# A branch hint for TensorE, one phase ahead of each compare-and-branch

## The chip, the cores and the metric

The kernel runs on one core of a Trainium2 chip. The metric is the device time of one execution in microseconds (us); a profiled execution also has a span, from its first recorded instruction to its last.

## The reference

The program is two gated layers over `x` (4 batches of 256 tokens by 128 channels) with a context `ctx_512` (4 by 1601 by 64). Layer 0 has causal self-attention plus cross-attention (16 heads of 8) and a mixture of 8 experts with grouped top-2 routing. Layer 1 has cross-attention and another mixture of 8 experts (GELU) with a shared expert.

```python
x = x + tanh(g_xattn[0]) * xattn0(layernorm(x), ctx_512)      # causal self + cross, 16 heads of 8
x = x + tanh(g_ffn[0])   * experts0(layernorm(x))             # 8 experts, top 2, SiLU
x = x + tanh(g_xattn[1]) * xattn1(layernorm(x), ctx_512)      # cross
x = x + tanh(g_ffn[1])   * experts1(layernorm(x)) 
# every attention: softmax(q @ k.T / sqrt(8)) @ v, per head
```

The softmax subtracts something from the scores before `exp`. What is subtracted does not change its result, only whether `exp` overflows.

## The kernel before

The work is cut into eight phases (`PHASES`), one per layer and batch. Two batches are under way at a time, so that while one phase's attention runs, the side work of the other batch (layer norm, projections, experts, and the preparation of the next phase's queries and keys) is slipped between its steps. `phase_slots()` writes this order out by hand. The five engines run through it, each with its own list of instructions, and meet at semaphores.

An attention step is: TensorE writes scores for 128 keys and 8 pairs of heads and tokens into PSUM (`score_cycle`, L1302, tile `score_ps`), ScalarE takes `exp` (L753, tile `probs`), TensorE multiplies with the values (`value_cycle`, L1335, tile `acc`). TensorE also does the side work (mostly L1390, tile `spare`). Two of these steps may be in flight.

Ahead of each phase the kernel chooses what to subtract in that phase's softmax. VectorE and TensorE work out a cheap bound per head (`bound`, `count`) and leave one number in `flag`. If it is 0, the bound is good enough. If it is 1, the exact maxima are needed, and a long piece of code computes all scores once more. TensorE's part of this choice is `exact_max`: it loads `flag` into a register (L1343) and branches (L1346). The long piece stands in the program right where it would be used, so that with `flag` 0 TensorE jumps over it, to two semaphore increments and on to the next phase slots. With these inputs all nine branches jump; no matmul of the long piece (L1364, L1371) is in the trace. VectorE has a branch of its own at the same nine places (`choose_shift`, L982).

There are nine branches on TensorE: two in the prologue (self, then cross attention of phase 0) and one in each of the phases 0 to 6, for the phase that follows. The branches are numbered here in order of time, first to ninth. The third, sixth and seventh prepare a phase of layer 0, whose long piece covers self and cross attention; the others cover one of the two.

About the time of each such branch, SyncE moves the next phase's keys into place: `place_keys` (L539) issues three DMA transfers of 800.5 KB each (`ko<-kp_cross`).

Of the kernel before, what the change touches and what calls it, by code (L numbers as in the profile page):

```python
# [14 lines left out]
P = 128  # L15
B, T, C = 4, 256, 128
TT = T // P
S, CC = 1601, 64
H, D = 16, 8
TILES_32, SLOTS = 4, 4  # L20
KT = -(-S // P)
LAST = S - (KT - 1) * P
CHUNK = 512
# [28 lines left out]
SLAB = 2 * CHUNK  # L52
# [4 lines left out]
SELF, CROSS = range(2)  # L57
# [10 lines left out]
PHASES = 2 * B  # L68
# [40 lines left out]
PLACE_K = 16 * len(K_PART)  # L109
PLACE_Q = 16 * len(Q_PART)  # L110
# [124 lines left out]
SLABS = (H * TT, H * TT * 2)  # L235
# [21 lines left out]
def flamingo(nc, x, ctx_512, g_xattn, g_ffn, Wk, bk, Wq, bq, Wv, bv, Wck, bck, Wcq, bcq, Wcv, bcv, Wp, bp,  # L257
             gate_w, w13, w2, W1q, b1q, W1k, b1k, W1v, b1v, W1o, b1o,
             gate1, Wf1, bf1, Wf2, bf2, Ws1, bs1, Ws2, bs2, route_scale, out):
    with ExitStack() as ctx:  # L260
# [10 lines left out]
        ident = sb("ident", [P, P])  # L271
        ident_bf = sb("ident_bf", [P, P], BF16)
        later_bf = sb("later_bf", [P, PAIR, P], BF16)
# [70 lines left out]
        shift = [qf[a][0:H, :] for a in (SELF, CROSS)]  # L344
        shift_tile = sb("shift_parts", [48, 2, T], F32R)
        shift_parts = [shift_tile[32 * a:32 * a + H] for a in (SELF, CROSS)]
        row_max = sb("row_max", [P, TT, H])
# [54 lines left out]
        q_placed = [sem("q_placed_self"), sem("q_placed_cross")]  # L402
        k_placed = [sem("k_placed_self"), sem("k_placed_cross")]
# [5 lines left out]
        slab_scored = sem("slab_scored")  # L409
        slab_reduced = sem("slab_reduced")  # L410
        max_ready = sem("max_ready")
        max_turned = sem("max_turned")
        max_taken = sem("max_taken")
        scores_ready = sem("scores_ready")
        probs_ready = sem("probs_ready")
# [43 lines left out]
        def wait_positive(eng, semaphore, value):  # L459
            if value > 0:  # L460
                eng.wait_ge(semaphore, value)
# [23 lines left out]
        def operands(F, a):  # L485

            return (k_self, q_self, v_self) if a == SELF else (k_cross[F % LANES], q_cross[F % LANES], v_cross[F % LANES])
# [11 lines left out]
        def slab(m):  # L499
            return score_ps[:, SLAB * (m % 2):SLAB * (m % 2) + SLAB]  # L500
# [12 lines left out]
        def job_number(F, a):  # L513

            return sum(a in calls_of(G) for G in range(F))
# [205 lines left out]
        def phase_slots():  # L721

            for step in FIRST:
                yield None, PROLOGUE, step
            for F in range(PHASES):
                for n, steps in enumerate(side_slots(F)):
                    yield FIRST_UNIT[F] + n, F, None
                    for counted, step in steps:
                        yield None, counted, step

            for u in range(2 * len(CYCLES), 2 * len(CYCLES) + 2 * LAG):
                yield u, EPILOGUE, None
            for step in side_steps(EPILOGUE):
                yield None, EPILOGUE, step
# [548 lines left out]
        def _(pe):  # L1283
# [53 lines left out]
                                       stop=(kt == TILES[a] - 1), skip_group_check=True)  # L1337
                mm.then_inc(probs_used, 1)

            def exact_max(F, i, last):  # L1340

                spare_read(pe, (F, "count", i))
                general = pe.value_load(flag[:], min_val=0, max_val=1)  # L1343
                calls = shift_calls(F, i)
                done, n = slabs_before(F, i), len(jobs_before(F, i))
                with pe.If(general == 1):  # L1346
                    wait_positive(pe, probs_ready, last)
                    m, k = done, n
                    for a in calls:
                        k_op, q_op, _ = operands(F + 1, a)  # L1350
                        pe.wait_ge(q_placed[a], PLACE_Q * (job_number(F + 1, a) + 1))
                        pe.wait_ge(k_placed[a], PLACE_K * (job_number(F + 1, a) + 1))
                        per = SLABS[a] // (H * TT)
                        for h in range(H):
                            r, j = divmod(h, SLOTS)
                            rows = slice(32 * r, 32 * r + 32)
                            for t in range(TT):
                                for part in range(per):
                                    if m - done >= 2:
                                        pe.wait_ge(slab_reduced, m - 1)  # L1360
                                    ps = slab(m)
                                    q = q_op[rows, j, t * P:t * P + P]
                                    if a == SELF:
                                        pe.matmul(ps[:, 0:P * (t + 1)], q, k_op[rows, j, 0:P * (t + 1)],  # L1364
                                                  start=True, stop=False, skip_group_check=True)
                                        mm = pe.matmul(ps[:, P * t:P * (t + 1)], later_bf[:, 0, :], ident_bf[:],
                                                       start=False, stop=True, skip_group_check=True)
                                    else:
                                        for c0 in range(part * SLAB, min((part + 1) * SLAB, S), CHUNK):
                                            c1 = min(c0 + CHUNK, S + S % 2)  # L1370
                                            mm = pe.matmul(ps[:, c0 - part * SLAB:c1 - part * SLAB], q,  # L1371
                                                           k_op[rows, j, c0:c1], start=True, stop=True,
                                                           skip_group_check=True)
                                    mm.then_inc(slab_scored, 1)
                                    m += 1
                        pe.wait_ge(max_ready, k + 1)
                        for t in range(TT):
                            mm = pe.transpose(slab(0)[0:H, t * P:t * P + P], row_max[:, t, :], ident[:])
                        mm.then_inc(max_turned, 1)
                        k += 1  # L1380
                        pe.wait_ge(max_taken, k)
                with pe.Else():
                    pe.sem_inc(slab_scored, sum(SLABS[a] for a in calls))
                    pe.sem_inc(max_turned, len(calls))

            def columns(out, w, x, start=True, stop=True):

# [14 lines left out]
                    mm = columns(ps[:, at + t * n:at + t * n + n], xT[:, t * P:t * P + P], w[:])  # L1402
                return mm

            def side(F, name, last):
                kind, i = name
                use = (F,) + name
                lane = (F + 1) % LANES
                if kind == "shift":
                    exact_max(F, i, last)  # L1410
                if kind not in SPARE_KINDS:
                    return

# [45 lines left out]
                ps = spare_take(pe, use)  # L1459

                if kind == "biases":
                    mm = pe.transpose(ps[:, 0:6], qk_b_rows, ident[0:6, 0:6])
                elif kind == "turn" and i < W13_TURNS + W2_TURNS:
                    for n in range(4):
                        mm = columns(ps[:, n * P:n * P + P], raw[:, i % RAW_SLOTS, n, :], ident[:])
                elif kind == "turn":
                    pe.transpose(ps[:, 0:8], late_b_rows, ident[0:8, 0:8])
                    mm = pe.transpose(ps[:, 8:8 + E], gate_rows, ident[0:E, 0:E])
                elif kind == "ctxT":
                    for n, (kt, rows) in enumerate(turned_pairs(i)):  # L1470
                        src = cx[0:rows, kt:min(kt + 2, KT), :].rearrange("p t c -> p (t c)")
                        mm = columns(ps[0:src.shape[1], n * P:n * P + rows], src, ident[0:rows, 0:rows])
                elif kind == "keys":
                    c0, c1 = context_chunks()[i]
                    c1 += (c1 - c0) % 2
                    for n in range(2):
                        mm = pe.matmul(ps[:, 0:c1 - c0], ck_w[layer_of(F + 1)][:, n, :], cxT[lane][:, c0:c1],  # L1477
                                       start=(n == 0), stop=(n == 1))
                elif kind == "values":
                    for n, (kt, rows) in enumerate(value_tiles(i)):  # L1480
                        mm = columns(ps[0:rows, n * C:n * C + C], cxT[lane][:, kt * P:kt * P + rows].bitcast(F32),
                                     cv_w[layer_of(F + 1)][:])
                elif kind in ("xT_attn", "xT_ffn"):
                    mm = turn(xn, ps)
                elif kind == "qk_self":
                    columns(ps[:, 0:T], qk_w["q"][:], xT[:])
                    mm = columns(ps[:, T:2 * T], qk_w["k"][:], xT[:])
                elif kind == "v_self":
                    if F == PROLOGUE:
                        pe.wait_ge(loaded_cross, 16 * CROSS_LOADS)  # L1490
                    mm = by_token(ps, 0, v_w)
                elif kind == "q_cross":
                    mm = columns(ps[:, 0:T], qk_w["cq" if layer_of(F + 1) == 0 else "q1"][:], xT[:])
                elif kind == "bound":
                    pe.matmul(ps[0:48, 0:T], bounds[:, 0, :], q_sign[:, 0, :], start=True, stop=False)
                    mm = pe.matmul(ps[0:48, 0:T], bounds[:, 1, :], q_sign[:, 1, :], start=False, stop=True)
                elif kind == "count":
                    calls = shift_calls(F, i)
                    for a in calls:
                        mm = pe.matmul(ps[0:1, 0:1], safe[32:48, a:a + 1], ones[32:48, :],  # L1500
                                       start=(a == calls[0]), stop=(a == calls[-1]))
                elif kind == "project":
                    for t in range(TT):
                        mm = columns(ps[:, t * C:t * C + C], yT[:, t * P:t * P + P], wp_sb[layer_of(F - 1)][:])
                elif kind == "router0":
                    mm = by_token(ps, 0, router_w[0])
                elif kind in ("gate", "up"):
                    for n in range(2):
                        mm = columns(ps[:, n * T:n * T + T], w13T[:, 4 * i + 2 * (kind == "up") + n, :], xT[:])
# [5 lines left out]
                elif kind == "hidden":  # L1515
# [5 lines left out]
                    else:  # L1521
                        columns(ps[0:HID, 0:T], ws1[:], xT[:])
                        mm = by_token(ps, T, router_w[1])
# [16 lines left out]
                spare_done(mm, use)  # L1540

            scored = 0
            for u, F, name in phase_slots():
                if name:
                    side(F, name, scored)
                else:
                    if u % 2 == 0 and u < 2 * len(CYCLES):
                        score_cycle(u // 2)
                        scored = u + 2
                    if u % 2 and u // 2 >= LAG:  # L1550
                        value_cycle(u // 2 - LAG)
# [27 lines left out]
```

## Time and profile before

| | |
|---|---|
| median of 3 runs | 700.17 us (699.22 to 702.66) |
| the profiled execution | 702.53 us |
| its span | 700.7 us |
| TensorE matmuls (PE) | busy 564.9 us, 81% |
| ScalarE (ACT) | busy 505.4 us, 72% |
| VectorE (DVE) | busy 337.3 us, 48% |
| mean granted TensorE clock | 0.936 of full |

Busy shares are means over eight phases. What one place is worth is read from the rows of that place: which engine stood still there, and what it stood still for. "issue" as the cause of a wait means that the engine waited for nothing that the profile shows.

### The profile page before, as it was taken

How to read it: one execution, taken by the hardware profiler on the slowest of the kernel's cores; microseconds unless marked ns; L12 is line 12 of the kernel's file. 1: busy time of each engine (PE TensorE's matmuls, PEld its weight loads, DVE VectorE, ACT ScalarE, POOL GpSimd, SP SyncE). 2: the span in 40 equal slices, each digit the busy share in tenths (PEclk: the TensorE clock that was granted, in tenths of full speed). 3: DMA queues.
4: the chain of work that ended last, by engine and by line, in shares of the span. 5: the costliest groups of instructions: out<-in, count | busy, mean ns of one | idle time of the engine just before them, and what ended most of it. 6: DMA issues, size and time to landing. Idle time of an engine off the chain costs nothing. (4 is left out here: it accounts for less than half of the span.)

```text
span 700.7 us, 24052 instructions
## 1 busy us (share of the span) xinstructions
PE 564.9 (81%) x10635; PEld 319.6 (46%) x10635; DVE 337.3 (48%) x1034; ACT 505.4 (72%) x613; POOL 11.5 (2%) x32
## 2 busy tenths in 40 slices
PE   3669895889979898798677877888987989878756
PEld 2447552455534454344343444455543555334334
DVE  6551461466514865346615473158641675213243
ACT  2348796876789568888756987776687855999842
POOL 3000000000000000000000000000000000000000
PEclk9589998999999999899989999999999999999886
DMA  5374114002220041120400204000400004100000
GB/s 170 94 248 124 48 58 147 2 2 79 67 65 3 2 144 35 25 84 2 144 22 7 79 3 146 11 3 2 143 32 5 2 3 143 34 2 2 2 10 8
DMA packets 30204, 38.61 MB, mean 55 GB/s; under 512 B 10408, under 2 KB 26374, under 8 KB 30086
## 3 DMA queue, kind: packets, MB, share of 16 engines
q1 hardware_dynamic: 29510, 35.30, 15.4%
q8 instruction: 94, 1.54, 1.0%
q0 software_dynamic: 576, 1.57, 0.7%
q14 instruction: 24, 0.20, 0.1%
HBM read 6.77 MB, written 0.52 MB: 10 GB/s over the span
## 5 line engine op out<-in xcount | busy, mean ns | idle before, releaser
L753 ACT ACTIVATE probs<-score_ps 128x1536 f32<-128x1536 f32 (+1 forms) x448 | 432.0, 1010 | 119.7 <-PE score_ps L1302 101.9
L1335 PE MATMUL acc<-probs,vo 128*9 128x256 f32 (+1 forms) x3328 | 228.9, 392 | 21.7 <-issue 13.9
L1302 PE MATMUL score_ps<-qo,ko 32*128 32x256 f32 (+1 forms) x1664 | 108.3, 335 | 49.0 <-ACT probs L753 40.8
L1335 PEld LDWEIGHTS acc<-probs,vo 128*9 128x9 f32 (+1 forms) x3328 | 81.6, 92 | 100.8 <-issue 26.8
L1302 PEld LDWEIGHTS score_ps<-qo,ko 32*128 32x128 f32 (+1 forms) x1664 | 64.0, 186 | 124.6 <-ACT probs L753 88.7
L1390 PE MATMUL spare<-xT,w13T 128*32 128x256 f32 x1024 | 68.0, 383 | 10.6 <-DVE hidT L1222 5.5
L1016 DVE STREAM_TRANSPOSE turned<-acc 128x512 f32<-128x512 f32 x24 | 17.2, 716 | 102.0 <-PE acc L1335 97.4
L1390 PEld LDWEIGHTS spare<-xT,w13T 128*32 128x32 f32 x1024 | 29.1, 110 | 37.1 <-DVE hidT L1222 13.1
L1390 PE MATMUL spare<-w2T,hidT 128*32 128x128 f32 x1024 | 34.2, 274 | 3.6 <-DVE hidT L1228 3.6
L820 ACT ACTIVATE qp_self<-spare 128x512 f32<-128x512 f32 x32 | 19.0, 595 | 21.2 <-PE spare L1390 20.7
L1222 DVE SCALAR_TENSOR_TENSOR hidT<-qp_self,spare 128x512 f32<-128x512 f32 x32 | 22.0, 687 | 23.5 <-ACT qp_self L820 22.4
L1390 PEld LDWEIGHTS spare<-w2T,hidT 128*32 128x32 f32 x1024 | 27.7, 110 | 10.3 <-DVE hidT L1228 5.9
L1390 PE MATMUL spare<-w_cv,cxT 128*32 128x128 f32 (+1 forms) x816 | 31.0, 291 | 1.6 <-ACT vo L803 1.6
L1228 DVE SCALAR_TENSOR_TENSOR hidT<-hidT,spare 128x512 f32<-128x512 f32 x32 | 22.0, 688 | 20.7 <-PE spare L1390 20.0
L1390 PEld LDWEIGHTS spare<-w_cv,cxT 128*32 128x32 f32 (+1 forms) x816 | 24.8, 117 | 7.2 <-ACT vo L803 1.8
L793 ACT ACTIVATE kf<-spare,qk_b 128x512 f32<-128x512 f32 (+1 forms) x32 | 18.7, 601 | 8.3 <-PE spare L1477 8.2
L1477 PE MATMUL spare<-cxT,w_ck 128*128 128x512 f32 (+1 forms) x64 | 20.7, 424 | 2.6 <-DVE w_ck L1129 2.0
L1170 DVE TENSOR_TENSOR cxT<-spare,cxT 64x512 fp32r<-64x512 f32 (+2 forms) x20 | 9.8, 488 | 25.6 <-ACT cxT L783 25.0
L1390 PE MATMUL spare<-ident,xn 128*32 128x128 f32 x256 | 11.9, 311 | 12.3 <-DVE xn L898 10.4
L803 ACT ACTIVATE vo<-spare 128x512 f32<-128x512 f32 (+1 forms) x32 | 16.6, 519 | 4.1 <-PE spare L1390 3.9
L1100 DVE SCALAR_TENSOR_TENSOR y<-spare,combine,y 128x128 f32<-128x128 f32 x56 | 17.0, 345 | 4.9 <-PE spare L1390 4.8
L1390 PE MATMUL spare<-ident,raw 128*32 128x128 f32 x384 | 15.0, 298 | 2.7 <-issue 2.0
(191 smaller groups left out, 526.1 us busy)
## 6 DMA issues: line engine op xcount, KB each, us to landing
ko<-kp_cross SPq DMA_DIRECT2D x26, 800.5 KB, 5.8
raw<-in_L_ffn_w_weight SPq DMA_DIRECT2D x12, 256.0 KB, 3.1
qo<-qp_cross SPq DMA_DIRECT2D x24, 128.0 KB, 2.1
cx<-in_ctx SPq DMA_DIRECT2D x4, 384.0 KB
qo_self<-qp_self SPq DMA_DIRECT2D x12, 128.0 KB, 2.3
ko_self<-kp_self POOLq DMA_DIRECT2D x12, 128.0 KB, 2.8
qo<-zeros SPq DMA_DIRECT2D x8, 128.0 KB, 3.3
xs<-in_x SPq DMA_DIRECT2D x4, 128.0 KB, 2.6
```

Of the source, the lines that this page charges most:

```text
L753: act.activation(dst, src, ACT.Exp, scale=SCALE).then_inc(probs_ready, 1)
L793: spare_free(act.activation(kf[:, c0:c1], ps[:, 0:c1 - c0], ACT.Identity, bias=qk_b[:, bias:bias + 1]), use)
L803: spare_free(act.activation(v_cross[lane][0:rows, k0:k0 + n, :, 0:D], ps[0:rows, 0:n * C].rearrange("p (t h d) -> p t h d", t=n, h=H), ACT ...
L820: act.activation(gate_tanh, ps[:], ACT.Tanh, scale=0.5).then_inc(tanh_ready, 1)
L1016: dve.transpose(turned[:].rearrange("p n b w -> p (n b w)"), acc[:]).then_inc(acc_read, 1)
L1100: ins = dve.scalar_tensor_tensor(ffn[lane][:, t, :], src, combine[:, t, e:e + 1], ffn[lane][:, t, :], ALU.mult, ALU.add)
L1222: spare_free(dve.scalar_tensor_tensor(hidT[:, i % 2, :, :].rearrange("p c t -> p (c t)"), gate_tanh, 1.0, ps[:], ALU.add, ALU.mult), use)
L1228: spare_free(dve.scalar_tensor_tensor(hid, hid, 0.5, ps[:], ALU.mult, ALU.mult), use)
L1302: mm = pe.matmul(score_ps[0:keys, at:at + nq], k_op[rows, PAIR * g + n, kt * P:kt * P + keys], q_op[rows, PAIR * g + n, q0:T], start=(n == ...
L1335: mm = pe.matmul(acc[32 * i:32 * i + D + 1, T * n + q0:T * n + T], v_op[0:keys, kt, h, :], probs[0:keys, k % PROBS, at:at + nq], start=(kt ...
L1390: mm = pe.matmul(out[c:d], w[:, c:d], x, start=start, stop=stop, skip_group_check=True)
L1477: mm = pe.matmul(ps[:, 0:c1 - c0], ck_w[layer_of(F + 1)][:, n, :], cxT[lane][:, c0:c1], start=(n == 0), stop=(n == 1))
```

## The change

The `If`/`Else` of TensorE is written out as a compare-and-branch with three named blocks: `pe_max_*` (the long piece, in the same place), `pe_bound_*` (the two increments) and `pe_on_*` (what follows). The branch now tests for 0 and takes the jump then; before it tested for 1. Each branch gets a hint, an instruction that names the branch and says that it will probably be taken. The first hint stands at the start of TensorE's program. Each other one stands at the head of the block that the preceding branch jumps to, that is one whole phase ahead of its branch. The long piece's instructions are the same.

```diff
-                with pe.If(general == 1):
-                    wait_positive(pe, probs_ready, last)
...
-                with pe.Else():
-                    pe.sem_inc(slab_scored, sum(SLABS[a] for a in calls))
-                    pe.sem_inc(max_turned, len(calls))
+                here = nc.cur_bb
+                pe.br_eq(general, 0, f"pe_bound_{F + 1}_{i}", f"pe_max_{F + 1}_{i}").branch_hint(hint)
+                nc.switch_bb(f"pe_max_{F + 1}_{i}", parent=here)
+                wait_positive(pe, probs_ready, last)
...
+                pe.br(f"pe_on_{F + 1}_{i}")
+                nc.switch_bb(f"pe_bound_{F + 1}_{i}", parent=here)
+                pe.sem_inc(slab_scored, sum(SLABS[a] for a in calls))
+                pe.sem_inc(max_turned, len(calls))
+                pe.br(f"pe_on_{F + 1}_{i}")
+                nc.switch_bb(f"pe_on_{F + 1}_{i}", parent=here)
...
             scored = 0
+            hint = pe.mark_branch_hint_location()
             for u, F, name in phase_slots():
                 if name:
-                    side(F, name, scored)
+                    side(F, name, scored, hint)
+                    if name[0] == "shift" and F < PHASES - 2:
+                        hint = pe.mark_branch_hint_location()
```

On TensorE, at the end of the second long piece, where the second branch lands, the program before has these rows (`score_ps<-ident,row_max` is the last work of the long piece; `ko_self`, `qo_self` are phase 0's keys and queries):

```order
L1371 MATMUL score_ps<-ko,qo 128x66
L1378 MATMUL score_ps<-ident,row_max 16x128 x2
L1346 UNCONDITIONAL_BRANCH
L1382 UNCONDITIONAL_BRANCH
L1302 MATMUL score_ps<-qo_self,ko_self 128x128 x8
L1312 MATMUL score_ps<-later_bf,ident_bf 32x256 x16
```

The changed program has the hint for the third branch there:

```order
L1373 MATMUL score_ps<-ko,qo 128x66
L1380 MATMUL score_ps<-ident,row_max 16x128 x2
L1384 UNCONDITIONAL_BRANCH
L1388 UNCONDITIONAL_BRANCH
L1553 BRANCH_PREFETCH_HINT
L1302 MATMUL score_ps<-qo_self,ko_self 128x128 x8
L1312 MATMUL score_ps<-later_bf,ident_bf 32x256 x16
```

One row is new, ahead of the first matmul of the landing place. At the third branch itself, still on TensorE, the changed program reads as follows, and the program before has the same rows under its own line numbers (`safe` and `flag` belong to the choice, L1366 and L1368 to the long piece):

```order
L1302 MATMUL score_ps<-qo,ko 128x256 x8
L1505 MATMUL spare<-ones,safe 1x1 x2
L1335 MATMUL acc<-probs,vo 9x256 x8
L1302 MATMUL score_ps<-qo,ko 128x256 x8
L1335 MATMUL acc<-probs,vo 9x256 x8
L1343 TENSOR_LOAD flag
L1343 ISA x2
L1347 COMPARE_AND_BRANCH
L1366 MATMUL score_ps<-ko_self,qo_self 128x128
L1368 MATMUL score_ps<-ident_bf,later_bf 128x128
```

Nothing moved here. The programs of the other four engines are the same as before.

## Rows read from the trace of the kernel before

**Rows 1.** The page's first part: span, and each engine's busy time.
```profile
span 700.7 us, 24052 instructions
PE 564.9 (81%) x10635; PEld 319.6 (46%) x10635; DVE 337.3 (48%) x1034; ACT 505.4 (72%) x613; POOL 11.5 (2%) x32
```

**Rows 2.** TensorE's waits: line, cause, us in total, times, longest us.
```profile
PE score_ps L1302 <- ACT probs L753: 45.3, 83, 4.5
PE acc L1335 <- issue: 13.9, 6, 5.7
PE score_ps L1302 <- issue: 7.6, 2, 6.0
```

**Rows 3.** Branch line L1346, stretch by stretch: count, ns min/median/max, first and last start (us).
```profile
L1346 PEldq COMPARE_BRANCH  x2: 251/346/441, 27.9 to 41.3; - x2
L1346 PEldq COMPARE_BRANCH  x1: 5250/5250/5250, 110.1 to 110.1; - x1
L1346 PEldq COMPARE_BRANCH  x1: 1107/1107/1107, 200.1 to 200.1; - x1
L1346 PEldq COMPARE_BRANCH  x1: 317/317/317, 278.4 to 278.4; - x1
L1346 PEldq COMPARE_BRANCH  x1: 5172/5172/5172, 346.9 to 346.9; - x1
L1346 PEldq COMPARE_BRANCH  x1: 3545/3545/3545, 434.1 to 434.1; - x1
L1346 PEldq COMPARE_BRANCH  x2: 339/382/426, 525.0 to 605.6; - x2
```

**Rows 4.** Timeline of TensorE's matmuls, 106 to 124: start, us, what [idle before].
```profile
108.58 1.05 PE L1335 MATMUL acc<-probs,vo 128*9 128x256 f32 x16
115.62 0.80 PE L1302 MATMUL score_ps<-qo,ko 32*128 32x256 f32 x8 [6.00 <-issue]
116.36 1.90 PE L1335 MATMUL acc<-probs,vo 128*9 128x256 f32 x16
118.18 0.80 PE L1302 MATMUL score_ps<-qo,ko 32*128 32x256 f32 x8
120.53 0.50 PE L1302 MATMUL score_ps<-qo,ko 32*128 32x256 f32 x8
122.58 0.46 PE L1302 MATMUL score_ps<-qo,ko 32*65 32x256 f32 x8 [0.52 <-ACT probs L753]
```

**Rows 5.** Busy time by stretch, with granted clock (PEclk) and DMA share.
```profile
110.00:115.60 5.60, 0.00 (x0) 0.01 (x1) 0.20 (x1) 0.58 (x2) 0.00 (x0) 0.78 0.50 164
115.60:118.20 2.60, 2.58 (x28) 0.99 (x28) 0.00 (x0) 1.74 (x2) 0.00 (x0) 0.50 0.03 6
```

**Rows 6.** DMA queues, whole run: packets, MB, share of 16 engines' time.
```profile
q8 instruction: 94, 1.54, 1.0%
```

**Rows 7.** DMA queues, 100 to 113 us.
```profile
q1 hardware_dynamic: 462, 2.48, 53.6%
q8 instruction: 1, 0.02, 0.6%
```

**Rows 8.** DMA queues, 113 to 115 us.
```profile
q8 instruction: 1, 0.02, 3.0%
```

**Rows 9.** DMA queues, 334 to 347.8 us.
```profile
q1 hardware_dynamic: 430, 2.46, 49.8%
```

**Rows 10.** DMA queues, 347.8 to 352.4 us.
```profile
q8 instruction: 2, 0.03, 5.4%
```

**Rows 11.** DMA queues, 420 to 430.9 us; it has no row of q8.
```profile
q1 hardware_dynamic: 431, 2.46, 63.2%
```

**Rows 12.** DMA queues, 435 to 437 us.
```profile
q8 instruction: 1, 0.02, 3.6%
```

**Rows 13.** Timeline of TensorE's matmuls, 277 to 282 and 520 to 532 us.
```profile
279.06 1.05 PE L1335 MATMUL acc<-probs,vo 128*9 128x256 f32 x16 [0.82 <-issue]
...
528.87 0.59 PE L1335 MATMUL acc<-probs,vo 128*9 128x256 f32 x2 [2.08 <-issue]
```

More of the change, by code:

```diff
@@ L1338, in value_cycle, with exact_max @@
                 mm.then_inc(probs_used, 1)
-            def exact_max(F, i, last):
+            def exact_max(F, i, last, hint):
                 spare_read(pe, (F, "count", i))
@@ L1345, in exact_max @@
                 done, n = slabs_before(F, i), len(jobs_before(F, i))
-                with pe.If(general == 1):
-                    wait_positive(pe, probs_ready, last)
[L1348 to L1376, printed above, removed]
-                        for t in range(TT):
[L1378 to L1381, printed above, removed]
@@ L1382, in exact_max @@
-                with pe.Else():
-                    pe.sem_inc(slab_scored, sum(SLABS[a] for a in calls))
-                    pe.sem_inc(max_turned, len(calls))
+                here = nc.cur_bb
+                pe.br_eq(general, 0, f"pe_bound_{F + 1}_{i}", f"pe_max_{F + 1}_{i}").branch_hint(hint)
+                nc.switch_bb(f"pe_max_{F + 1}_{i}", parent=here)
+                wait_positive(pe, probs_ready, last)
+                m, k = done, n
+                for a in calls:
+                    k_op, q_op, _ = operands(F + 1, a)
+                    pe.wait_ge(q_placed[a], PLACE_Q * (job_number(F + 1, a) + 1))
+                    pe.wait_ge(k_placed[a], PLACE_K * (job_number(F + 1, a) + 1))
+                    per = SLABS[a] // (H * TT)
+                    for h in range(H):
+                        r, j = divmod(h, SLOTS)
+                        rows = slice(32 * r, 32 * r + 32)
+                        for t in range(TT):
+                            for part in range(per):
+                                if m - done >= 2:
+                                    pe.wait_ge(slab_reduced, m - 1)
+                                ps = slab(m)
+                                q = q_op[rows, j, t * P:t * P + P]
+                                if a == SELF:
+                                    pe.matmul(ps[:, 0:P * (t + 1)], q, k_op[rows, j, 0:P * (t + 1)],
+                                              start=True, stop=False, skip_group_check=True)
+                                    mm = pe.matmul(ps[:, P * t:P * (t + 1)], later_bf[:, 0, :], ident_bf[:],
+                                                   start=False, stop=True, skip_group_check=True)
+                                else:
+                                    for c0 in range(part * SLAB, min((part + 1) * SLAB, S), CHUNK):
+                                        c1 = min(c0 + CHUNK, S + S % 2)
+                                        mm = pe.matmul(ps[:, c0 - part * SLAB:c1 - part * SLAB], q,
+                                                       k_op[rows, j, c0:c1], start=True, stop=True,
+                                                       skip_group_check=True)
+                                mm.then_inc(slab_scored, 1)
+                                m += 1
+                    pe.wait_ge(max_ready, k + 1)
+                    for t in range(TT):
+                        mm = pe.transpose(slab(0)[0:H, t * P:t * P + P], row_max[:, t, :], ident[:])
+                    mm.then_inc(max_turned, 1)
+                    k += 1
+                    pe.wait_ge(max_taken, k)
@@ L1403, in by_token, with side @@
                 return mm
-            def side(F, name, last):
+            def side(F, name, last, hint):
                 kind, i = name
@@ L1409, in side @@
                 if kind == "shift":
-                    exact_max(F, i, last)
+                    exact_max(F, i, last, hint)
                 if kind not in SPARE_KINDS:
```

## The prediction

> **What bounds the kernel now.** I read the page's first part, then the list of waits, then the lines of the branch, then the timeline and the DMA queues around the long branches.
>
> The page's first part gives no engine the whole span: TensorE's matmuls fill 81% of it and ScalarE 72% [rows 1]. The two run as a pair: ScalarE waits for scores, TensorE for `exp`. The list of waits shows that most of TensorE's time lost on ScalarE is in 83 short waits (45.3 us). Eight waits have another look: 13.9 + 7.6 us with the cause "issue", up to 6.0 us each [rows 2]. In those TensorE had no instruction to run.
>
> The branch's own rows say where [rows 3]. Nine branches, all jumping: five take 0.25 to 0.44 us, the fourth 1.11, and the third, sixth and seventh 5.25, 5.17 and 3.55 us. The timeline around the third shows the cost: the matmuls at 108.58 end at 109.63, the next begin at 115.62 [rows 4]. From 110 to 115.6 TensorE does nothing and ScalarE works 0.58 us [rows 5], so nothing hides this stall.
>
> Why only three are long shows in the queue that carries instructions. It moved 94 packets, 1.54 MB, so 16 KB each [rows 6]. Counting TensorE's program in order (a weight load and a matmul per product, twice over where the operands are fp32, as the timeline's x16 for 8 program rows shows) gives 24,272 instructions with the jumped pieces, so 258 per packet: I take 256. Counting packets from 0, the branches stand and land so: first 0.97 to 1.51, second 3.27 to 4.32, third 13.70 to 15.28, fourth 27.04 to 28.08, fifth 38.51 to 39.55, sixth 47.63 to 49.21, seventh 59.06 to 60.64, eighth 72.85 to 73.89, ninth 84.32 to 85.36. So the third and sixth jump over a whole packet; the others land in the packet that follows. My reading is that while TensorE works in one packet, only the next one in order is fetched. The long jumps then ask for a packet that nobody has asked for; the fourth and seventh stand at the very start of a packet, when the next one has only just been asked for.
>
> The fetch is also late. From 100 to 113 us the queue moved one instruction packet, while the data queue kept the DMA engines 53.6% busy with the next phase's keys [rows 7]; the packet that the third branch waits for comes after 113.0 [rows 8], some 3 us after the branch began, when the keys have moved. Around the sixth, the keys fill the engines again up to 347.8 [rows 9]; then two instruction packets come together [rows 10]: the 48th, asked for on entering the 47th, and the 49th, asked for by the branch. Before the seventh, no packet comes from 420 to 430.9, again under the keys [rows 11]; the one for its landing comes after 435 [rows 12].
>
> **The change part by part.**
>
> *The long piece and the new polarity* cost nothing: the long piece is in the same place and not run, and a jump was taken at all nine branches before. Program positions shift by at most 9 instructions, under 0.04 of a packet, so no branch or landing changes its packet.
>
> *What a hint does* no row shows. The bounds: nothing; or the whole excess of the long branches. I take the mechanism that fits a hint which names its branch from afar: it is kept, and when TensorE enters the packet that holds the branch, the landing packet is fetched in place of the next in order. For all but the third and sixth that is the same packet at the same time, so they keep their durations.
>
> *Third branch.* Packet 13 is entered at about 101 us: that is where the single instruction packet of [rows 7] lies, well ahead of the keys. Fetching packet 15 there instead of 14 has it ready 8 us before the branch. The branch falls from 5.25 to the 0.34 us of the middle short one [rows 3]: 4.9 us. The clock adds something: after the stall the granted clock is 0.50, the lower of its two levels, from 115.6 to 118.2 [rows 5], and two matmul groups run long. Score groups start 2.56 and 2.35 us apart, then 2.05 [rows 4]: 0.5 + 0.3 = 0.8 us lost. Together 5.7 us (4.9 if the clock falls anyway).
>
> *Sixth branch.* Packet 47 is entered under the keys, so whichever packet is asked for there comes after 347.8. What the hint saves is the one that comes first: the two took 5.4% of 16 engines over 4.6 us, 4.0 us of packet time. Begun together and moved one behind the other they take t and 2t, so t is 1.3 us. The branch falls from 5.17 to about 3.8 us: 1.3 us. Bounds: nothing, or 4.8 us (5.17 - 0.34) plus the clock.
>
> *Seventh branch.* The packet it lands in is the next in order anyway. 0 us; bounds 0 and 3.2.
>
> *The hints themselves.* Eight stand at a landing, where TensorE's queue is empty, so each delays the first matmul. Such an instruction is not in the trace; bounds 0 and the shortest branch, 0.25 us [rows 3]. I take 0.12 us, the middle, as it fetches nothing itself: 8 x 0.12 = 1.0 us (0 to 2.0). The trace's landings leave 0.82 us idle even after a short branch [rows 13], with nothing but issue to wait for, so I hide none of it. The one at the start hides under TensorE's wait for the constants.
>
> A rule of the Trainium skill ("Advanced Engine Details and Errata", section Control Flow Timing) puts a compare-and-branch at about 108 ns. The trace disagrees on this engine: the shortest is 251 ns. By the rule the third branch would give 5.1 us instead of 4.9.
>
> *What is late next.* Packet 16 is asked for at the landing, now near 110.4 and under the keys, and so comes at about 113 like the one before and is usable by 115.4. The landing at 15.28 leaves 0.72 of a packet to run; before, that took from 115.6 to about 123. It will not be waited for. VectorE and the DMA queues are ahead of TensorE there, so the time saved is kept: everything after meets at semaphores and moves as one.
>
> *Sum.* -5.7 - 1.3 + 1.0 = -6.0 us. Against the profiled execution: 702.5 - 6.0 = 696.5 us. That one lies 2.4 us above the median of the runs, 700.2; so the median becomes **694 us**. Its own range: 4.9 + 0 - 2.0 = 2.9 us saved at least, 5.7 + 1.3 = 7.0 at most, so 693 to 697.5.
>
> **The rivals.**
>
> *All three stalls go.* The landing packet is fetched as soon as the hint is met and is still there a phase later. Then the sixth gives 4.8 + 0.8 and the seventh 3.2 + 0.8 as well: 700.2 - 5.7 - 5.6 - 4.0 + 1.0 = 686 us. For it: the hint stands early enough to be ahead of every key transfer. Against it: from the third branch on, 2,000 to 3,100 instructions, 8 to 12 packets, pass between hint and branch.
> The Trainium skill ("Runtime: NRT & Kernel Launch", section Instruction fetch mechanics) gives TensorE's instruction memory as 2048 instructions, refilled in blocks of 256, with a window of two pages that a taken branch must hit or else wait for a fetch. The packets of 16 KB agree, and so does the third branch. By the memory's size eight packets could be kept, by the window two; either way a packet fetched at the hint is pushed out first, which speaks against this rival and leaves its time as it is.
>
> *Nothing happens.* The hint is dropped, or too far away to be of use. 700.2 plus 0 to 2.0: 701 us. For it: no row shows a hint at work, and a fetch asked for under the keys is late whoever asks.
>
> *Slower.* The hint fetches at once, in place of the next packet in order, and the landing packet is gone again at the branch. Then after each of the eight hints TensorE runs dry at the end of the packet it landed in. The trace has the price of that: after the eighth branch, which lands 0.11 before its packet's end, TensorE waits 2.08 us at 528.87 [rows 13]. 8 x 2.1 + 1.0 = 18 us: 718 us. It decides if a hint acts when it is met and not when its branch comes near. Against it: a fetch to be used at once would not need to name the branch.
>
> *Given back.* The third's 5.7 us is partly lost to a later wait, as on packet 16 or on a transfer under way: half of it kept gives 700.2 - 2.9 - 0.7 + 1.0 = 697.6 us. Against it: nothing else is late from 105 to 124 us.
>
> **How the numbers follow.** Forecast 0.45, all three 0.15, nothing 0.22, slower 0.12, given back 0.06. The predicted time is that of the likeliest, 694 us. The range 685 to 702 us holds all but the slower case and part of the case of all three, some 0.19. A measurement here tells 0.5% (3.5 us) from no change, so the lines are at 696.7 and 703.7 us. Faster: the forecast and all three, 0.60. The same: nothing and given back, 0.28. Slower: 0.12.
>
> **What would show it.** In the changed profile the third branch should take 0.25 to 0.45 us, with about 1 us of idle time before its next matmul and the full clock after it; the sixth about 3.8 us; the seventh still about 3.5; the six others unchanged. The instruction queue should move 92 packets, as the 14th and 48th (counted from 0) are left out; 94 would say that they are fetched as well. TensorE's waits on issue should fall from 21.5 to about 16 us. It is wrong if the third branch stays above 5 us (nothing happens), if the seventh falls under 1 us (all three), or if waits of 2 us on issue appear within a packet's length of each hint (slower).

## The result, and the profile after

The changed kernel takes 695.4 us (median of 16 runs, 692.88 to 699.2) against 700.31 us of the kernel before (median of 16, 699.22 to 703.25): a ratio of **0.9927** (95%: 0.991 to 0.9943), or 5.1 us less (4.0 to 6.3). The forecast was 694 us, 6.0 us less. Ratios are of fast executions; one slow execution of the fifth experiment (703.76 us) is left out of its ratio.

The profiled execution took 694.61 us against 702.53, 7.9 us less. The two single executions lie on different sides of their medians (0.8 us below and 2.2 above), so their spans overstate the gain by some 3 us; what the traces are good for is the place of the gain. The page's first part and the queue of instructions, after:

```profile
span 692.9 us, 24061 instructions
PE 560.8 (81%) x10635; PEld 316.1 (46%) x10635; DVE 337.4 (49%) x1034; ACT 505.3 (73%) x613; POOL 11.6 (2%) x32
...
q8 instruction: 92, 1.51, 0.9%
```

The work is the same [rows 1]: as many matmuls, ScalarE as long. Two packets of instructions fewer were moved than before [rows 6]. The nine branches after, and the hints (count, ns min/median/max, first and last start in us):

```profile
L1347 PEldq COMPARE_BRANCH  x1: 256/256/256, 27.9 to 27.9; - x1
L1347 PEldq COMPARE_BRANCH  x1: 1411/1411/1411, 45.7 to 45.7; - x1
L1347 PEldq COMPARE_BRANCH  x1: 336/336/336, 109.9 to 109.9; - x1
L1347 PEldq COMPARE_BRANCH  x1: 679/679/679, 194.3 to 194.3; - x1
L1347 PEldq COMPARE_BRANCH  x1: 336/336/336, 271.5 to 271.5; - x1
L1347 PEldq COMPARE_BRANCH  x1: 3167/3167/3167, 339.3 to 339.3; - x1
L1347 PEldq COMPARE_BRANCH  x1: 3619/3619/3619, 425.3 to 425.3; - x1
L1347 PEldq COMPARE_BRANCH  x1: 366/366/366, 516.8 to 516.8; - x1
L1347 PEldq COMPARE_BRANCH  x1: 439/439/439, 597.5 to 597.5; - x1
L1553 PEldq BRANCH_PREFETCH_HINT  x8: 31/36/41, 28.6 to 517.5; - x8
```

Against [rows 3] the third fell from 5.25 to 0.34 us and the sixth from 5.17 to 3.17; the seventh stayed. The second rose from 0.44 to 1.41, which was not foreseen. (The ninth hint, at the program's start, is not in the rows.)

The starts of the branches date the gain. The second starts 4.4 us later than before, but the third starts at 109.9 where it started at 110.1: the kernel before has two waits between them, 2.0 us on issue and 1.5 us for keys, that this trace does not have. From the third to the sixth it was 236.8 us and is now 229.4, 7.4 less. From the sixth to the seventh it was 87.2 and is 86.0, 1.2 less. Behind the seventh, the stretches differ by at most 0.6 us. Of the 7.4 us, 5.5 lie at the third branch; about 1.2 lie at the fourth and 0.7 near 290 us (the last two are taken up in the first experiment). TensorE's timeline around the third branch, after (start, us, what, idle time before it):

```profile
108.38 1.05 PE L1335 MATMUL acc<-probs,vo 128*9 128x256 f32 x16
...
110.70 0.51 PE L1302 MATMUL score_ps<-qo,ko 32*128 32x256 f32 x8 [1.27 <-ACT probs L753]
...
114.80 0.51 PE L1302 MATMUL score_ps<-qo,ko 32*128 32x256 f32 x8 [0.51 <-ACT probs L753]
```

From the matmuls before the branch to the first after it are now 2.32 us (108.38 to 110.70), where they were 7.04 [rows 4]. The next two score groups follow within 4.10 us, 2.05 each, and each takes 0.51 us, where the first two after the stall had taken 0.80. The wait is now put down to ScalarE, no longer to issue. The clock by the windows view, for the stretch behind the branch (length, then sums for PE, PEld, DVE, ACT, POOL, and granted clock, DMA share and GB/s):

```profile
109.90:112.50 2.60, 1.49 (x24) 0.65 (x24) 0.09 (x1) 1.74 (x2) 0.00 (x0) 1.00 0.97 324
```

The clock is 1.00, the higher of its two levels, where it was 0.50 behind the stall [rows 5]. TensorE's waits on issue on the lines of its attention steps, after (us in total, times, longest; the line of the side work, `spare`, has 1.1 us more, 3.2 before):

```profile
PE acc L1335 <- issue: 14.2, 9, 3.9
PE score_ps L1302 <- issue: 2.9, 1, 2.9
PE score_ps L1312 <- issue: 2.8, 1, 2.8
```

They sum to 19.9 us, where 16 were forecast from the 21.5 of [rows 2]. Of the two waits of L1302 there, the 6.0 us at the third branch are gone; the other, 1.6 us in the prologue, is now 2.9. The row of L1312 is new and lies in the prologue too. Its timeline, after:

```profile
30.50 1.04 PE L1312 MATMUL score_ps<-later_bf,ident_bf 128*32 128x256 bf16 x15
34.32 0.37 PE L1312 MATMUL score_ps<-later_bf,ident_bf 128*32 128x256 bf16 x1 [2.78 <-issue]
...
47.57 0.70 PE L1302 MATMUL score_ps<-qo_self,ko_self 32*128 32x128 f32 x8 [2.93 <-issue]
```

TensorE stops in the middle of a group of sixteen matmuls that wait for nothing: it has run out of instructions, shortly after the first branch landed. The queue of instructions shows what is late. In the kernel before, a packet comes while the first branch is near; with the change none comes from 24 to 31 us, and the next one begins at 31.9, when TensorE has stopped. Before, 24 to 31 us:

```profile
q8 instruction: 1, 0.02, 1.1%
```

### The profile page after: what moved, and what is told of

It reads as the page before. It is cut to its first block and busy times, and to the rows that moved or that the text cites. A ratio compares the mean times of both kernels' runs of the same rounds, so it can differ in the third digit from the quotient of the medians.

```text
span 692.9 us, 24061 instructions
## 1 busy us (share of the span) xinstructions
PE 560.8 (81%) x10635; PEld 316.1 (46%) x10635; DVE 337.4 (49%) x1034; ACT 505.3 (73%) x613; POOL 11.6 (2%) x32
## 5 line engine op out<-in xcount | busy, mean ns | idle before, releaser
L1335 PE MATMUL acc<-probs,vo 128*9 128x256 f32 (+1 forms) x3328 | 225.6, 387 | 20.5 <-issue 14.2
L1302 PE MATMUL score_ps<-qo,ko 32*128 32x256 f32 (+1 forms) x1664 | 106.6, 330 | 43.8 <-ACT probs L753 43.3
L1302 PEld LDWEIGHTS score_ps<-qo,ko 32*128 32x128 f32 (+1 forms) x1664 | 62.6, 182 | 118.2 <-ACT probs L753 91.9
L1211 DVE SCALAR_TENSOR_TENSOR xs<-spare,gates,xs 128x256 f32<-128x256 f32 x8 | 3.9, 484 | 27.4 <-PE spare L1395 27.4
```

What stands on the lines that cost most here:

```text
L1302: mm = pe.matmul(score_ps[0:keys, at:at + nq], k_op[rows, PAIR * g + n, kt * P:kt * P + keys], q_op[rows, PAIR * g + n, q0:T], start=(n == ...
L1335: mm = pe.matmul(acc[32 * i:32 * i + D + 1, T * n + q0:T * n + T], v_op[0:keys, kt, h, :], probs[0:keys, k % PROBS, at:at + nq], start=(kt ...
```

## The experiments

All were timed beside the kernel before on the same chip, 700.86 us there for the first four and 700.46 for the others. Branch rows are read as above.

**1. Hints on the third and sixth branch only** (2, the other seven only, and 3, all but the first, differ in the tuple):

```diff
-            hint = pe.mark_branch_hint_location()
+            n_branch, hinted = 1, (3, 6)
+            hint = pe.mark_branch_hint_location() if n_branch in hinted else None
```

> Only the third and the sixth branch have hints, each a phase ahead as in the change. If a hint is kept until TensorE enters the packet that holds its branch, and the landing packet is then fetched in place of the next, these two hold the whole gain: third branch 0.25 to 0.45 us, sixth about 3.2, seventh about 3.6, 92 instruction packets, and the first matmuls of the prologue as in the kernel before (no wait on issue of 2.8 us near 34 us). Ratio to the kernel before 0.985 to 0.992, no worse than the change. If the gain came from the new form of the branch or from hints in general: a third or less of it, ratio above 0.996.

Measured: 693.96 us, ratio 0.9893 (0.986 to 0.9926). Third, fourth and sixth branch, the queue of instructions, and the prologue's group of sixteen:

```profile
L1347 PEldq COMPARE_BRANCH  x1: 352/352/352, 107.7 to 107.7; - x1
L1347 PEldq COMPARE_BRANCH  x1: 600/600/600, 192.0 to 192.0; - x1
L1347 PEldq COMPARE_BRANCH  x1: 3047/3047/3047, 338.1 to 338.1; - x1
```

```profile
q8 instruction: 92, 1.51, 0.9%
```

```profile
30.40 1.04 PE L1312 MATMUL score_ps<-later_bf,ident_bf 128*32 128x256 bf16 x16
```

Two hints do all that the nine do, and both missing packets are theirs. The prologue's stall is gone. The fourth branch, which here has no hint, takes 0.60 us too. From the fourth to the fifth, this run takes 78.1 us, as before (78.3), where the change took 77.2; experiment 5, with no hint at all, takes 76.8. So the 1.2 us found there above are not the hints' work. They go with the clock behind the fourth landing: 0.56 before and 0.57 here, 1.00 in the change and in experiment 5. The 0.7 us near 290 us are not theirs either: from the fifth to the sixth the second experiment, without the hints of the third and sixth, takes 67.9 us, the change 67.8.

**2. Hints on the other seven.**

> All hints but those of the third and the sixth branch. By the same theory: third about 5.2 us, sixth 4 to 5.2, seventh about 3.6, 94 instruction packets, no gain: ratio 0.998 to 1.005, and the two waits on issue of 2.8 us in the prologue (near 34 and 47 us) are there as in the change. If hints help in general, or the new form of the branch does, the ratio is 0.992 to 0.996.

Measured: 702.55 us, ratio 1.0017 (0.9993 to 1.0041), that is -0.5 to +2.9 us. Third and sixth branch, queue, prologue:

```profile
L1347 PEldq COMPARE_BRANCH  x1: 5277/5277/5277, 107.4 to 107.4; - x1
L1347 PEldq COMPARE_BRANCH  x1: 5177/5177/5177, 343.7 to 343.7; - x1
```

```profile
q8 instruction: 94, 1.54, 0.9%
```

```profile
34.01 0.37 PE L1312 MATMUL score_ps<-later_bf,ident_bf 128*32 128x256 bf16 x1 [2.48 <-issue]
```

The seven give nothing, the seventh's among them (3.82 us). As the hints are in the program here too, and its branch has the new form, neither of these alone makes the gain. The prologue's stall is back, so it comes with these seven; yet the third branch starts at 107.4 us, not later than in the first experiment (107.7) without that stall.

**3. Hints on all but the first.**

> All hints but that of the first branch, which jumps within one packet. If that hint keeps the packet after from being asked for (the landing packet is the one TensorE is in), the wait on issue of 2.8 us near 34 us is gone and the second branch takes about 0.44 us again instead of 1.41; the ratio is 0.985 to 0.993, as the prologue may have slack. If the prologue's new waits have another cause (DMA transfers that happen to be in the way), they stay.

Measured: 696.12 us, ratio 0.9931 (0.9906 to 0.9955). The second branch and the prologue:

```profile
L1347 PEldq COMPARE_BRANCH  x1: 476/476/476, 41.5 to 41.5; - x1
```

```profile
30.52 1.05 PE L1312 MATMUL score_ps<-later_bf,ident_bf 128*32 128x256 bf16 x16
```

The stall and the longer second branch come and go with the first hint. In the two traces that have it a phase ahead, the change and the second experiment, TensorE stops for 2.8 and 2.5 us and the second branch takes 1.41 and 0.72; in the other eight there is no such stop and it takes 0.35 to 0.48. From 24 to 31 us these eight move one packet of instructions, and those two none. None is left out for it: the second experiment still moves 94. The end does not show the stall: with the hint the ratio is 0.9927, without it 0.9931.

**4. Each hint right ahead of its branch**, in `exact_max` before the load of `flag`, in place of a phase ahead:

```diff
+                hint = pe.mark_branch_hint_location()
                 spare_read(pe, (F, "count", i))
```

> All nine hints, each right ahead of the load of its own flag, so a few us ahead of its branch and, for the third and sixth, when TensorE is already in the branch's packet. If a hint is looked at only on entering a packet, it comes too late: third about 5.2 us, 94 packets, ratio 0.998 to 1.003. If it is acted on when met, too: the fetch for the third is asked for at about 107 us, under the key transfers, and comes near 113 as before, so the third branch gains at most 0.5 us, but the sixth's and third's packets in order are left out or fetched besides; ratio 0.994 to 1.0. Either way it gives less than a hint a phase ahead. If only the fact of a hint matters: as the change, 0.993.

Measured: 701.01 us, ratio 0.9998 (0.9976 to 1.002).

```profile
L1348 PEldq COMPARE_BRANCH  x1: 5146/5146/5146, 107.0 to 107.0; - x1
L1348 PEldq COMPARE_BRANCH  x1: 4397/4397/4397, 343.7 to 343.7; - x1
```

```profile
q8 instruction: 94, 1.54, 0.9%
```

All 94 packets are moved again and the third branch is long again. A hint that TensorE meets only inside the packet of its branch is too late to change which packet is fetched. Whether it is acted on at all is not told apart by the third: its landing packet comes 2.9 us after the branch began (109.9 against 107.0), as before (113.0 against 110.1), and a fetch asked for a little sooner would wait for the same keys. (The sixth is 0.8 us shorter than in the second experiment. Its landing packet begins at the same moment in both traces, 344.7; the packet in order begins at 344.0 here and 344.6 there, so that the two overlap less.)

**5. No hints; the keys of phases of layer 0 are moved only after the branch.** SyncE waits for a new semaphore that TensorE raises on either way out of the branch:

```diff
+            if a == CROSS and F > 0 and layer_of(F) == 0:
+                eng.wait_ge(chosen, F + 2)
...
+                pe.sem_inc(chosen, 1)
```

> The kernel with the new form of the branch but no hint; SyncE now issues the key transfers of the three phases of layer 0 only after TensorE's branch. If the key transfers delay the packets, the third branch falls from 5.2 to about 3.4 us (ask, about 1 us to begin, 1 us of packet, 1.4 us to resume), the sixth from 5.2 to about 3.4, the seventh stays near 3.5 or falls, with 94 packets. Ratio 0.992 to 0.998, less if the keys now come too late for the next phase (then TensorE waits for a DMA there). If the transfers have nothing to do with it: third and sixth still above 5 us.

Measured: 695.09 us, ratio 0.9926 (0.9896 to 0.9955). Third, sixth and seventh branch:

```profile
L1350 PEldq COMPARE_BRANCH  x1: 3810/3810/3810, 106.0 to 106.0; - x1
L1350 PEldq COMPARE_BRANCH  x1: 3585/3585/3585, 341.1 to 341.1; - x1
L1350 PEldq COMPARE_BRANCH  x1: 2256/2256/2256, 426.0 to 426.0; - x1
```

With the keys out of the way each of the three branches is 1.3 to 1.6 us shorter than in [rows 3] (1.44, 1.59, 1.29). The packet that the third waits for begins 1.1 us after the branch, where it began after 2.9. The rest is the fetch itself, which nobody had asked for in time. TensorE waits for keys once, 1.1 us in the prologue, where the kernel before waits 1.5 us; so the later keys cost no wait here.

**6. The keys late, and hints on the third, sixth and seventh.**

> As e5_keys_late, with hints a phase ahead for the third, sixth and seventh branch. If what is left of the sixth with its hint (3.1 us) is the wait for the key transfers, it falls to 0.3 to 0.5 us, as the third; the seventh stays above 2 us, as its packet is asked for just ahead of it. 92 packets. Ratio 0.981 to 0.988. If the sixth keeps about 3 us, something else holds it (for example that its packet is entered too shortly before it).

Measured: 689.1 us, ratio 0.9836 (0.9803 to 0.987). The same three branches:

```profile
L1350 PEldq COMPARE_BRANCH  x1: 348/348/348, 107.3 to 107.3; - x1
L1350 PEldq COMPARE_BRANCH  x1: 423/423/423, 337.9 to 337.9; - x1
L1350 PEldq COMPARE_BRANCH  x1: 2371/2371/2371, 417.8 to 417.8; - x1
```

With the keys out of the way the sixth's hint does its whole work (0.42 us, where the change left 3.17): the landing packet moves at 334.9, 3 us ahead of the branch. The seventh's does nothing: its landing packet is the next in order, hinted or not. Behind the third branch, short now, there is a wait for a transfer of queries. The change does not have it; experiment 8, with late keys too, has 1.3 us of it:

```profile
117.09 0.51 PE L1305 MATMUL score_ps<-qo_self,ko_self 32*128 32x256 f32 x8 [1.24 <-DMA qo_self<-shift_parts]
```

**7. The keys as before; hints on the third, sixth, seventh and ninth; the jumped pieces of the sixth and ninth made longer** by 128 instructions each that never run:

```diff
-                    for t in range(TT):
+                    for t in {3: 17, 6: 33}.get(F, 1) * list(range(TT)):
```

That shifts all that stands behind by half a packet: the seventh and ninth branch now jump over a whole packet, as the third and sixth do, and the eighth lands well ahead of its packet's end.

> Hints for the third, sixth, seventh and ninth branch, keys as before. The long pieces that are jumped over at the sixth and at the ninth branch are made longer by 128 instructions (the two transposes at their end repeated), so that the seventh branch stands 0.62 into its packet instead of 0.12 and lands two packets on instead of in the next, the eighth lands at 0.40 of its packet instead of 0.90, and the ninth too lands two packets on. By the theory the hints now skip four packets: the queue moves them all but four, and as half a packet more is jumped over twice, 91 in all; third about 0.34, sixth about 3.1, seventh 0.3 to 1.5 (its packet is still asked for under the keys), ninth 0.4; the wait on issue of 2 us after the eighth's landing is gone. Ratio 0.977 to 0.986. If position in the packet means nothing: as e1_third_sixth, 0.989, seventh 3.6.

Measured: 685.77 us, ratio 0.9776 (0.9746 to 0.9807). Sixth, seventh and ninth branch, the queue, and the landing of the eighth:

```profile
L1347 PEldq COMPARE_BRANCH  x1: 3287/3287/3287, 336.0 to 336.0; - x1
L1347 PEldq COMPARE_BRANCH  x1: 605/605/605, 420.5 to 420.5; - x1
...
L1347 PEldq COMPARE_BRANCH  x1: 353/353/353, 585.6 to 585.6; - x1
```

```profile
q8 instruction: 91, 1.49, 0.9%
```

```profile
509.63 1.05 PE L1335 MATMUL acc<-probs,vo 128*9 128x256 f32 x16 [1.06 <-issue]
```

The seventh's landing packet now begins at 418.8, 1.7 us ahead of the branch, where it began 1.2 us behind it in the change. Two things moved for that: the branch stands half a packet further in, so that its packet is entered earlier, and its landing is one packet on, so that the hint can act. No run has the pads without hints, so what each gives stays open. Four packets are left out and the program is one longer: 94 - 4 + 1 = 91. Here the sixteen matmuls of the landing run through. The same landing in the first experiment breaks off after 13 of 16 matmuls and waits, by the count for the next packet:

```profile
516.58 1.04 PE L1335 MATMUL acc<-probs,vo 128*9 128x256 f32 x13 [0.82 <-issue]
519.87 0.60 PE L1335 MATMUL acc<-probs,vo 128*9 128x256 f32 x3 [2.25 <-issue]
```

**8. The edits of 5 and 7 together.**

> e7_pads with the key transfers after the branch as in e6. By the theory all nine branches take under 1 us. Ratio 0.972 to 0.982. If the later keys cost as much as they free, it is no better than e7_pads.

Measured: 681.46 us, ratio 0.972 (0.9689 to 0.975), the fastest of all. Third, sixth and seventh branch, and TensorE's waits on issue on two lines, in the whole run:

```profile
L1350 PEldq COMPARE_BRANCH  x1: 338/338/338, 105.6 to 105.6; - x1
L1350 PEldq COMPARE_BRANCH  x1: 427/427/427, 336.2 to 336.2; - x1
L1350 PEldq COMPARE_BRANCH  x1: 346/346/346, 417.9 to 417.9; - x1
```

```profile
PE acc L1338 <- issue: 4.9, 5, 1.2
PE score_ps L1305 <- issue: 1.9, 1, 1.9
```

None of the nine branches takes 0.5 us any more, and the waits on issue of these two lines are 6.8 us, from 21.5 before [rows 2].

## Why the prediction was right, and where its steps failed

**What a hint does: right.** It is kept for a phase, and acts about when TensorE enters the packet of its branch: the landing packet is fetched in place of the next one. 92 packets say that two are left out, those jumped over. The queue says when: from 97 to 112 us, from well ahead of the third branch until it has landed, one packet moves, at 100.5 us as before (100.9), and the branch no longer waits:

```profile
q8 instruction: 1, 0.02, 0.5%
```

The sixth agrees: its hint is a phase old, and its fetch still comes late under the keys. Experiment 4 adds that a hint met inside that packet leaves 94 packets and the time as it was. The Trainium skill ("Runtime: NRT & Kernel Launch", section Instruction fetch mechanics) has a taken branch stall when its target is outside a window of two pages. The rows agree: without a hint, the two branches that land two packets on take 5.2 us, and 3.6 to 3.8 even with the DMA engines free of keys. The seventh shows that being inside is not enough. Its landing packet is the next one, but is asked for too late, and it takes 3.6 us.

**Third branch: right.** 0.336 us for a forecast of 0.34; 5.5 us gained where the forecast had 5.7, the clock's part included, and the clock did stay up.

**Sixth branch: the term was too small.** It said that the branch falls to about 3.8 us, by 1.3; it fell to 3.17, by 2.0. The second of the two packets before (347.9 to 348.0 us) and the only one after (340.0 to 340.1), each in the 0.1 us in which it begins, where the view counts its whole time (packets, MB, share of 16 engines):

```profile
q8 instruction: 1, 0.02, 163.4%
q8 instruction: 1, 0.02, 66.9%
```

That one packet is enough now is right, and so is the reading of the pair as t and 2t: 163.4% of 16 engines over 0.1 us is 2.6 us, and the first took 1.4. But t, 1.3 us in the working, is 1.1 for the packet alone, so that 1.5 us were saved there; the rest of the 2.0 lies in its beginning 0.8 us after the branch where it was 1.0, and in the time from its end to the next instruction. From the sixth branch to the seventh, only 1.2 of the 2.0 us are left between the two traces. The clock, which the working has here only in its upper bound, takes 0.6 of the difference. Behind the shorter stall TensorE runs at 0.50 for 4.0 us. Before, the granted clock was 0.58 over the first 3.6 us and 1.00 over the next 2.0. The same matmuls, as far as the second group of scores, take 6.2 us where they took 5.6. That the packet is late because it is asked for under the keys is shown by experiment 6, where it falls to 0.42 us.

**Seventh branch: right**, 0 us (3.62 against 3.55).

**The hints themselves: too dear.** They were put at 0.12 us each, 1.0 us in all. They take 0.031 to 0.041 us each, 0.3 us for the eight.

**"For all but the third and sixth that is the same packet at the same time": wrong for the first.** The prediction's count placed its landing in the packet after the branch. The count passed each transpose twice where TensorE passes it once, which makes 24,202 instructions, and took the program to begin at a packet's start. The places at which TensorE runs dry after the second and the eighth landing fit about 0.22 of a packet ahead of it. Counted so, the first branch goes from 1.18 to 1.71, inside packet 1. Its hint names a packet that is already there, and the next one is not asked for until TensorE reaches the end of this one: hence the stop at 31.5 us and the longer second branch. That the first hint does this is shown by experiments 1 to 3, and that the next packet then comes late, at 31.9 for 26.3 us, by the queue; that the landing is in the branch's own packet is my reading of the positions. On such positions the count of 91 packets in experiment 7 rests too. For the other eight branches the corrected count changes no case.

Of what the prediction named as markers, "six others unchanged" and "waits on issue about 16 us" therefore failed: the second branch is longer and the fourth shorter (0.68 for 1.11), and 5.7 of the 19.9 us are in the prologue, where it was 1.6. Without these 4.1 us more, 15.8 would be left.

**The sum.** Third 5.5 and sixth 1.2, less at most 0.3 for the hints: 6.4 us, of which the runs show 5.1 (4.0 to 6.3). That 5.1 lies so near the forecast's 6.0 is in part luck: the working had the gain at the sixth's branch 0.7 us too small and the hints 0.7 us too dear, while the clock behind the sixth and the stall in the prologue, which the sum did not have, took away. What the stall costs at the end stays open. From the first branch to the third, the two traces with it take 79.5 and 82.0 us, the eight without it 77.7 to 82.2. The seven hints that contain it cost between -0.5 and 2.9 us, and the change and the third experiment differ by less than their intervals. The first experiment, without it, has the best ratio of the three, but its interval overlaps both others.

**The rivals.** "All three go" fails on the seventh, and in experiment 6, with the keys away, its hint still gives nothing where the sixth's gives all; a packet fetched at the hint and kept would have served both. "Nothing" fails on the third branch; it is what the too late hints of experiment 4 give. "Slower" expected a stall after each of eight hints: there is one new stall, in the prologue, and it goes with the first hint, which is not one of those eight. "Given back": the third's gain is whole at the sixth branch.

## What to carry to other kernels

Where an engine stands still for several us on "issue" behind a jump, count its instructions in fetch packets: here a hint helped where the jump passes a whole packet, did nothing where the landing is in the next one, and stalled the engine where by the count it is in the same one. Put the hint at least a packet ahead of its branch, and keep large transfers out of the time in which the landing packet is fetched. Where the landing cannot be hinted, moving the code by half a packet with instructions that never run is an edit of its own, and here, with hints where they then act, the larger one (0.9776 against the 0.9893 of hints on the third and sixth alone).

## What the runs showed of the hardware

- A hint does not add a fetch, it changes one: 94 packets become 92, and the hint of the first branch, whose landing is by the count in its own packet, leaves TensorE without instructions for 2.8 us.
- A packet of instructions waits behind data in the DMA engines: 5.25 us at a branch under 2.4 MB of keys, 3.81 without them.
- A landing that is by the count close to its packet's end costs 2.25 us a moment later, though the branch itself takes 0.35 us (experiment 1); half a packet away from there the wait is gone (experiment 7).
- The shortest compare-and-branch on TensorE was 0.25 us before [rows 3] and 0.256 after, for the first branch, and 0.233 in five of the experiments. The Trainium skill ("Advanced Engine Details and Errata", section Control Flow Timing) has about 108 ns; the measured branches of TensorE take more than twice that.
